# Sparse experts in a 12-stage decoder: early weight loads by a fixed order of blocks, and gate and up products with turned rows stationary

## The chip, the core and the metric

The kernel runs on one core of a Trainium2 chip. The metric is device time in microseconds (us), the median of three runs. Engines: PE (TensorE matmul; PEld is its weight load), DVE (VectorE), ACT (ScalarE), POOL (GpSimd) and SP (SyncE, which issues most transfers).

## What is computed

A decoder of four layers, each with self-attention, cross-attention and a feed-forward part, on x of 4 x 256 tokens by 256 features, each part followed by `x = layernorm(x + part(x))`. The change touches the last part, the feed-forward of layer 3, a mixture of 64 experts of inner width 96, of which every token takes 8:

```python
logits = x @ gate_weight.T                       # 1024 tokens, 64 experts
scores = softmax(logits)
topk_w, topk_idx = top_k(scores, 8)
topk_w = topk_w / sum(topk_w)
# for every (token, chosen expert e):
g = x @ w_gate[e]; u = x @ w_up[e]               # 256 -> 96
out = (silu(g) * u) @ w_down[e]                  # 96 -> 256
y = sum over the 8 of out * topk_w
```

## The kernel before

Rows are kept as X, 128 partitions by 8 tiles of 256 features, and turned as XT. Each of twelve stages loads its weights as one pack into one of two arenas, a stage ahead. Stage 11 is l3_ffn, the function that the change is about. It has four blocks of code; a block ends with a barrier at which every engine, SP too, has to arrive before any goes on.

- `l3f_logits` (through `project`, whose barrier has line L228): TensorE computes the router's logits. SP meanwhile stores X to DRAM as moe_rows (L2378).
- `l3f_route` (L2395): softmax and top 8 on DVE; TensorE ranks tokens within experts. The 8192 chosen pairs are laid into blocks of 128 slots so that each expert has whole blocks, one expert behind the other; 127 blocks are always enough (`blocks = experts - 1 + T * chosen // P`). DVE builds place1 from base and rank (L2419, L2422), then one-hots of the block (in_block, L2436) and of the slot (in_slot, L2437) for each of 8 tiles; ACT scales in_block by the token's number (L2456); TensorE multiplies them to a list of tokens by block and slot (L2476), token_ids. Slots that no token fills get token 0. Each block's expert goes to SP as experts_row; blocks behind the last used one get expert 63.
- `l3f_experts`: for b in 0..126 POOL gathers the block's 128 rows of moe_rows (L2498, a ring of 8), SP reads the block's expert and loads its 320 KB of weights (L2509, L2512; a ring `w_ring` of 6, so load b waits for down(b - 6)) and stores the block's result (L2506). TensorE, in this order in each round: turn(b + 2) (two transposes, L2525), gates(b + 1) (L2536: gate and up, each in two chunks of 128 features, weights stationary, 128 rows moving, f32, two passes a product, so 8 passes), down(b) (L2545, h stationary, the expert's down weights of 256 columns moving, two passes). DVE: copy of the turned rows to xT (L2583), then h = silu * up (L2610). ACT: silu(b) (L2565), then the copy of the result y(b - 1) (L2572), in that order. At b = 8 DVE normalises the scores, and at b = 20, 30 .. 90 it computes one tile of the weights by place, three steps of 512 columns each.
- `l3f_combine`: POOL gathers each token's 8 results (L2632), DVE weighs and adds them (L2649), the layer norm and the store follow.

The gate and up products write bank 2 or 3 with the 96 inner features on partitions, so that h is at once in the form that down needs as its stationary operand.

Of the kernel before, what the change touches and what calls it, by code (L numbers as in the profile page):

```python
# [82 lines left out]
def pieces(stage, a):  # L83
# [62 lines left out]
    if stage == 10:  # L146
        return {}
    return {"router": by_rows(a["L3_ffn_gate_weight"].T), "numbers": everywhere(np.arange(P, dtype=np.float32)),
            "token": np.arange(T, dtype=np.float32).reshape(TILES, P).T,
# [1582 lines left out]
def l2_xattn(k, w):  # L1732
# [12 lines left out]
    with ExitStack() as ctx:  # L1745
# [307 lines left out]
        layernorm_in(k, "l2x_out", rows_out(wp, oT, D), extras=(lambda i: bp,))  # L2053

# [284 lines left out]
def l3_ffn(k, w):  # L2339
# [7 lines left out]
    numbers, token, earlier = w("numbers"), w("token"), w("earlier")  # L2347
    F16 = mybir.dt.float16
    x_ring, w_ring, y_ring = 8, 6, 8
    with ExitStack() as ctx:  # L2350
# [11 lines left out]
        numbers16 = sb("numbers16", [P, P], F16)  # L2362
# [9 lines left out]
        silu, h = sb("silu", [P, 2, P]), sb("h", [P, 2, P])  # L2372
# [3 lines left out]

        def store_rows(sp):
            sp.dma_start(k.moe_rows.rearrange("(i p) d -> p i d", p=P), k.X[:, :, :]).then_inc(rows_stored, 16)  # L2378

        def constants(pool):  # L2380
# [8 lines left out]
                 "scaled", "listed")  # L2389
        (max_ready, exp_ready, kept_ready, ranked, expert_ready, expert_turned, digits_ready, slot_ready, by_block,  # L2390
         scaled_ready, listed) = (k.sem("l3f_" + n) for n in names)
# [3 lines left out]
        with nc.Block("l3f_route") as block_:  # L2395
            @block_.vector
            def _(dve):
# [10 lines left out]
                for i in range(TILES):  # L2408
# [25 lines left out]
                dve.wait_ge(digits_ready, 1)  # L2434
                for i in range(TILES):
                    nc.vector.tensor_tensor(in_block[:, i, :, :], *one_hot(block16, i), ALU.is_equal).then_inc(by_block, 1)  # L2436
                    nc.vector.tensor_tensor(in_slot[:, i, :, :], *one_hot(slot16, i), ALU.is_equal).then_inc(slot_ready, 1)  # L2437
                    if i == 0:
                        step(nc.vector.tensor_scalar(tmp[:, 0, :], ends[:, :], token[:, 0:1], None, ALU.is_le))
                        step(nc.vector.tensor_reduce(expert[:, :], tmp[:, 0, :], AX.X, ALU.add))  # L2440
                        nc.vector.tensor_scalar(expert[:, :], expert[:, :], float(experts - 1), None,
                                                ALU.min).then_inc(expert_ready, 1)
                    if i == 1:
                        dve.wait_ge(expert_turned, 1)
                        nc.vector.tensor_copy(experts_row[:, :], k.bank(3)[:1, :P])
                        nc.vector.tensor_copy(place_ids[:, :, :], places[:, :, :])
                dve.wait_ge(listed, 1)
                nc.vector.tensor_copy(token_ids[:, :], k.bank(2)[:, :P])

            @block_.scalar  # L2450
            def _(act):
                act.wait_ge(max_ready, 1)
                nc.scalar.activation(p[:, :, :], p[:, :, :], ACT.Exp).then_inc(exp_ready, 1)
                for i in range(TILES):
# [30 lines left out]
        names = ("x_turned", "x_copied", "gates_done", "silu_done", "h_done", "down_done", "y_copied", "weighed")  # L2485
        x_turned, x_copied, gates_done, silu_done, h_done, down_done, y_copied, weighed = (
            k.sem("l3f_" + n) for n in names)
        gathered = [k.sem(f"l3f_gathered{n}") for n in range(x_ring)]
        loaded = [k.sem(f"l3f_loaded{n}") for n in range(w_ring)]
        y_stored = [k.sem(f"l3f_y_stored{n}") for n in range(y_ring)]  # L2490
        with nc.Block("l3f_experts") as block_:
# [11 lines left out]
            def _(sp):  # L2503
# [4 lines left out]
                for b in range(blocks):  # L2508
                    e = sp.value_load(experts_row[0:1, b:b + 1], min_val=0, max_val=experts - 1)  # L2509
# [9 lines left out]
            def _(pe):  # L2519
# [9 lines left out]
                def gates(b):  # L2529
# [259 lines left out]
```

## Time and profile before

| | us |
|---|---|
| median of three runs | 2001.31 (2001.13 to 2006.78) |
| profiled execution, device time | 2008.73 |
| its span, first to last instruction | 2006.9 |
| mean granted TensorE clock | 0.83 |
| l3f_logits and l3f_route, 1612.1 to 1655.0 | 42.9 |
| l3f_experts, 1655.0 to 1912 | 257 |
| l3f_combine, 1912 to the end | 95 |

Times in a row count from the span's start. L12 is line 12 of the kernel. A name out<-in is a tile's; what stands in brackets behind a row is the engine's idle time before it and what ended it. SPq and PEq are the sequencers. A transfer's issue is SP's own time, its landing comes later. The granted clock of TensorE is 0.5 or 1.0 of 2.4 GHz.

### The profile page before, as it was taken

The page shows a single profiled execution, that of the slowest core. Times are in us where ns is not written, and L with a number is a line of the kernel's source. Part 1 is how long each engine was busy: PE and PEld are TensorE (multiplying, and loading weights), DVE is VectorE, ACT ScalarE, POOL GpSimd, SP SyncE. Part 2 cuts the span into 40 slices and gives each one's busy share as a digit, 9 for nine tenths or more (in the row PEclk, how much of TensorE's full clock was granted, in tenths as well). Part 3 has the DMA queues.
Part 4 walks back from the last instruction along what each step waited for, and adds up shares of the span by engine and source line. Part 5 has one row for each costly group of instructions (what it writes and reads, how often), then busy time and mean ns, then how long its engine had stood idle before and what let it go on. Part 6 is the DMA issues. An engine that isn't in the chain of part 4 may idle for free. (4 is left out here: it accounts for less than half of the span.)

```text
span 2006.9 us, 25998 instructions
## 1 busy us (share of the span) xinstructions
PE 1532.5 (76%) x8419; PEld 930.6 (46%) x8419; DVE 1180.8 (59%) x2272; ACT 837.7 (42%) x1638; POOL 552.8 (28%) x577
## 2 busy tenths in 40 slices
PE   6899779985267477776899987998997948998700
PEld 4656535554143122245344444335564637887600
DVE  3537642246745799988999984543365463443234
ACT  2237421213624665624999972210463122333200
POOL 0100200212020699944000001111102406554266
PEclk9999889998679699998555558998798958999755
DMA  2100000011000000001333330000000009999833
GB/s 83 42 26 2 2 21 0 25 55 48 1 29 0 0 1 0 0 1 76 61 72 74 73 60 32 1 0 1 1 2 15 1 21 294 341 336 289 227 100 102
DMA packets 117814, 126.19 MB, mean 63 GB/s; under 512 B 75089, under 2 KB 93649, under 8 KB 116273
## 3 DMA queue, kind: packets, MB, share of 16 engines
q1 hardware_dynamic: 108512, 99.48, 16.3%
q0 software_dynamic: 9168, 25.05, 5.0%
q8 instruction: 69, 1.13, 0.2%
q14 instruction: 65, 0.52, 0.1%
HBM read 88.97 MB, written 18.74 MB: 54 GB/s over the span
## 5 line engine op out<-in xcount | busy, mean ns | idle before, releaser
L1638 POOL TENSOR_TENSOR l_drive<-l_area,l_xpad 128x512 f32<-128x512 f32 x128 | 158.4, 1270 | 90.4 <-ACT l_xpad L1656 90.4
L1612 PE MATMUL psum<-l_drive,consts 128*128 128x512 f32 x256 | 136.1, 635 | 37.8 <-DVE l_drive L1703 37.8
L435 POOL TENSOR_TENSOR rstd<-var,minus_half 128x1 f32<-128x1 f32 x96 | 61.1, 637 | 370.0 <-DVE var L406 370.0
L2498 POOL DMA_INDIRECT l3f_rows<-moe_rows,l3f_token_ids x127 | 120.6, 950 | 154.1 <-PE psum L2525 107.3
L2031 ACT ACTIVATE l2x_rings<-psum,l2x_mx,l2x_q_s 128x1024 f32<-128x1024 f32 x128 | 154.2, 1205 | 8.6 <-DVE l2x_mx L2002 6.5
L1988 DVE TENSOR_REDUCE l2x_mx<-psum 128x1 f32<-128x1024 f32 x128 | 155.4, 1215 | 0.9 <-PE psum L1954 0.9
L1697 DVE TENSOR_TENSOR_SCAN l_state<-psum,l_drive 128x512 f32<-128x512 f32 x128 | 152.1, 1208 | 5.0 <-ACT psum L1669 5.0
L2536 PE MATMUL psum<-l3f_xT,l3f_of_expert 128*96 128x128 f32 x1016 | 140.2, 283 | 18.4 <-DMA l3f_of_expert<-in_experts 18.2
L2583 DVE COPY l3f_xT<-psum 128x256 f32<-128x256 f32 x127 | 53.9, 425 | 156.6 <-PE psum L2525 156.2
L1954 PE MATMUL psum<-l2x_kT,l2x_qT 48*128 48x512 bf16 x256 | 129.9, 612 | 14.1 <-ACT l2x_rings L2031 5.8
L354 ACT ACTIVATE XT<-psum 128x256 f32<-128x256 f32 x88 | 33.8, 384 | 242.5 <-PE psum L375 242.5
L2536 PEld LDWEIGHTS psum<-l3f_xT,l3f_of_expert 128*96 128x96 f32 x1016 | 123.6, 170 | 23.0 <-DMA l3f_of_expert<-in_experts 22.6
L425 POOL TENSOR_TENSOR R<-X,arena 128x256 f32<-128x256 f32 x24 | 16.5, 693 | 375.6 <-SPq L358 375.6
L935 DVE TENSOR_REDUCE mx<-psum 128x2 f32<-128x512 f32 (+1 forms) x128 | 79.1, 620 | 64.0 <-PE psum L867 63.1
L1669 ACT ACTIVATE psum<-l_area,l_a_neg 128x510 f32<-128x510 f32 x128 | 87.9, 688 | 46.0 <-DVE l_state L1697 45.6
L2545 PE MATMUL psum<-l3f_of_expert,l3f_h 96*128 96x256 f32 x254 | 89.7, 436 | 6.4 <-DVE l3f_h L2610 6.4
L1612 PEld LDWEIGHTS psum<-l_drive,consts 128*128 128x128 f32 x256 | 44.5, 194 | 105.1 <-DVE l_drive L1703 87.2
L2565 ACT ACTIVATE l3f_silu<-psum 96x128 f32<-96x128 f32 x127 | 34.7, 273 | 129.4 <-PE psum L2536 129.4
L1998 DVE TENSOR_SCALAR l2x_rings<-l2x_rings 128x1024 bf16<-128x1024 f32 x128 | 87.2, 682 | 0.6 <-ACT l2x_rings L2031 0.6
L375 PE MATMUL psum<-consts,X 128*128 128x128 f32 x176 | 41.4, 321 | 45.4 <-DVE X L410 45.4
L1964 PEld LDWEIGHTS psum<-identity_bf,l2x_rings 128*128 128x128 bf16 x512 | 49.5, 138 | 57.1 <-DVE l2x_rings L1998 56.3
L2632 POOL DMA_INDIRECT l3f_rows<-moe_out,l3f_place_ids x64 | 61.8, 966 | 45.0 <-DMA moe_out<-l3f_y_out 26.4
(475 smaller groups left out, 3321.3 us busy)
## 6 DMA issues: line engine op xcount, KB each, us to landing
l3f_of_expert<-in_experts SPq DMA_DIRECT2D x127, 320.0 KB, 5.4
moe_out<-l3f_y_out SPq DMA_DIRECT2D x127, 128.0 KB, 5.5
arena<-in_pack SPq DMA_DIRECT2D x1, 3660.0 KB, 12.3
arena<-in_pack SPq DMA_DIRECT2D x1, 3277.0 KB, 10.5
arena<-in_pack SPq DMA_DIRECT2D x1, 2688.0 KB, 9.9
arena<-in_pack SPq DMA_DIRECT2D x1, 2303.0 KB, 8.4
l3f_rows<-moe_rows,l3f_token_ids POOLq DMA_INDIRECT x127, 5.8
arena<-in_pack SPq DMA_DIRECT2D x1, 1538.0 KB, 6.8
```

The costliest lines, as they stand in the source:

```text
L935: nc.vector.tensor_reduce(mx[:, p % 4, :], two_heads(p), AX.X, ALU.max, negate=True)\
L1612: nc.tensor.matmul(sum_bank(c), k.identity[:, :], drive[:, (4 * i + c) % 8, :], start=n == 0, stop=n == states - 1, skip_group_check=True) ...
L1638: nc.gpsimd.tensor_tensor(drive[:, (4 * i + c) % 8, :], dx[:, c, half * HALF:(half + 1) * HALF], b_copy[:, i % 2, :], ALU.mult).then_inc(d ...
L1669: nc.scalar.activation(decay_bank(c).rearrange("p (b t) -> p b t", b=2)[:, :, 1:], source[:, :, 1:], ACT.Exp, scale=a_neg[:, c, n:n + 1]). ...
L1697: nc.vector.tensor_tensor_scan(state[:, c, :], decay_bank(c), drive[:, (4 * i + c) % 8, :], 0.0, ALU.mult, ALU.add).then_inc(scanned, 1)
L1954: last = nc.tensor.matmul(score_banks(i)[:, half, :], qT[rows, h // 2, tile * P:(tile + 1) * P], kT[rows, h // 2, half * HALF:(half + 1) * ...
L1988: nc.vector.tensor_reduce(mx[:, i % 4, 0:1], score_banks(i), AX.XY, ALU.max, negate=True).then_inc(max_taken, 1)
L1998: nc.vector.tensor_scalar(whole[:, u % 4, :], e[:, u % 3, :], ROUND, -ROUND, ALU.add, ALU.add).then_inc(rounded, 1)
L2031: nc.scalar.activation(e[:, i % 3, :], score_banks(i).rearrange("p b t -> p (b t)"), ACT.Exp, bias=mx[:, i % 4, 1:2], scale=q_s[:, i:i + 1 ...
L2498: nc.gpsimd.indirect_dma_start(rows[:, b % x_ring, :], None, k.moe_rows, bass.IndirectOffsetOnAxis(token_ids[:, b:b + 1], 0)).then_inc(gat ...
L2536: last = nc.tensor.matmul(k.bank(2 + b % 2)[:inter, n * P:(n + 1) * P], wgu[:, b % w_ring, c, n * inter:(n + 1) * inter], xT[:, b % 3, c, ...
L2545: nc.tensor.matmul(k.bank(4 + b % 2)[:, :D], h[:inter, b % 2, :], wd[:inter, b % w_ring, :], start=True, stop=True, skip_group_check=True) ...
```

## The change

1. Blocks get a fixed order: block e is the first block of expert e for e in 0..63, whether or not it is used; blocks 64 to 126 hold what doesn't fit into the first ones, expert by expert. n_blocks counts further blocks only; place1 becomes rank + 128 * (first_block + (rank >= 128) * (base + 63 - first_block)).
2. `w_ring` is 40 instead of 6. The first 40 loads of weights are issued by SP in l3f_logits, behind the store of the rows; in l3f_experts SP loads blocks 40 to 126, each behind down(b - 40), and reads the expert from experts_row from block 64 on only.
3. To make room, the two arenas are given back before the last stage, whose pack gets a buffer of its own, and the semaphores of the second cross-attention are cleared behind it.
4. Slots that no token fills get token p on partition p instead of token 0 (in_block is scaled by token - slot, and p is added at the end), and unused blocks get expert p instead of 63. The scaling of in_block moves from ACT to POOL (a product with from_slot).
5. Gate and up: the turned rows are stationary, the weights of both move, 192 columns, two chunks, two passes each. h then has the rows on partitions; TensorE turns it (turn_h), DVE copies it (copy_h), and down takes hT. The order on TensorE becomes turn(b + 3), gates(b + 2), turn_h(b + 1), down(b); on DVE gated(b + 1), copy_x(b + 3), copy_h(b + 1). ACT's order stays.

```diff
@@ l3_ffn
-    x_ring, w_ring, y_ring = 8, 6, 8
+    x_ring, w_ring, y_ring = 8, 40, 8
         def store_rows(sp):
             sp.dma_start(k.moe_rows.rearrange("(i p) d -> p i d", p=P), k.X[:, :, :]).then_inc(rows_stored, 16)
+            for e in range(w_ring):
+                sp.dma_start(of_expert[:, e, :], k.experts[e]).then_inc(loaded[e], 16)
...
+                step(nc.vector.tensor_scalar(n_blocks[:, :], n_blocks[:, :], -1.0, 0.0, ALU.add, ALU.max))
...
-                step(nc.vector.scalar_tensor_tensor(
-                    place1[:, :, :], base[:, :].unsqueeze(1).broadcast_to([P, TILES, experts]), float(P),
-                    k.bank(0).rearrange("p (i e) -> p i e", i=TILES), ALU.mult, ALU.add))
+                step(nc.vector.tensor_tensor(base[:, :], base[:, :], to_further, ALU.add))
+                by_expert = lambda t: t.unsqueeze(1).broadcast_to([P, TILES, experts])
+                ranks = k.bank(0).rearrange("p (i e) -> p i e", i=TILES)
+                step(nc.vector.scalar_tensor_tensor(place1[:, :, :], ranks, float(P), by_expert(base[:, :]),
+                                                    ALU.is_ge, ALU.mult))
+                step(nc.vector.tensor_tensor(place1[:, :, :], place1[:, :, :], by_expert(first_block), ALU.add))
+                step(nc.vector.scalar_tensor_tensor(place1[:, :, :], place1[:, :, :], float(P), ranks,
+                                                    ALU.mult, ALU.add))
...
+                nc.vector.scalar_tensor_tensor(from_slot[:, :, :], slot16[:, :, :], -1.0,
+                                               token.unsqueeze(2).broadcast_to([P, TILES, chosen]),
+                                               ALU.mult, ALU.add).then_inc(digits_ready, 1)
...
-                nc.vector.tensor_copy(token_ids[:, :], k.bank(2)[:, :P])
+                nc.vector.tensor_scalar(token_ids[:, :], k.bank(2)[:, :P], token[:, 0:1], None, ALU.add)
...
-                    act.wait_ge(by_block, i + 1)
-                    nc.scalar.activation(in_block[:, i, :, :], in_block[:, i, :, :], ACT.Copy,
-                                         scale=token[:, i:i + 1]).then_inc(scaled_ready, 1)
+            def _(pool):
+                pool.wait_ge(digits_ready, 2)
+                    pool.wait_ge(by_block, i + 1)
+                    nc.gpsimd.tensor_tensor(in_block[:, i, :, :], in_block[:, i, :, :],
+                                            from_slot[:, i, :].unsqueeze(2).broadcast_to([P, chosen, P]),
+                                            ALU.mult).then_inc(scaled_ready, 1)
...
-                for b in range(blocks):
-                    e = sp.value_load(experts_row[0:1, b:b + 1], min_val=0, max_val=experts - 1)
+                for b in range(min(w_ring, experts), blocks):
+                    if b == experts:
+                        sp.wait_ge(row_ready, 1)
+                    e = b if b < experts else sp.value_load(experts_row[0:1, b - experts:b - experts + 1], min_val=0,
+                                                            max_val=experts - 1)
...
-                    for n in range(2):
-                        for c in range(DC):
-                            last = nc.tensor.matmul(k.bank(2 + b % 2)[:inter, n * P:(n + 1) * P],
-                                                    wgu[:, b % w_ring, c, n * inter:(n + 1) * inter], xT[:, b % 3, c, :],
-                                                    start=c == 0, stop=c == DC - 1, skip_group_check=True)
+                    for c in range(DC):
+                        last = nc.tensor.matmul(k.bank(2 + b % 2)[:, :2 * inter], xT[:, b % 3, c, :],
+                                                wgu[:, b % w_ring, c, :], start=c == 0, stop=c == DC - 1,
+                                                skip_group_check=True)
...
+                def turn_h(b):
+                    pe.wait_ge(h_done, b + 1)
+                    if b >= 2:
+                        pe.wait_ge(h_copied, b - 1)
+                    nc.tensor.transpose(k.bank(6 + b % 2)[:inter, :P], h[:, b % 2, :],
+                                        k.identity[:, :]).then_inc(h_turned, 1)
...
-                    if b + 2 < blocks:
-                        turn(b + 2)
-                    if b + 1 < blocks:
-                        gates(b + 1)
+                    if b + 3 < blocks:
+                        turn(b + 3)
+                    if b + 2 < blocks:
+                        gates(b + 2)
+                    if b + 1 < blocks:
+                        turn_h(b + 1)
                     down(b)
...
+                def copy_h(b):
+                    dve.wait_ge(h_turned, b + 1)
+                    if b >= 2:
+                        dve.wait_ge(down_done, b - 1)
+                    nc.vector.tensor_copy(hT[:inter, b % 2, :], k.bank(6 + b % 2)[:inter, :P]).then_inc(h_copied, 1)
...
+                    if b + 1 < blocks:
+                        gated(b + 1)
+                    if b + 3 < blocks:
+                        copy_x(b + 3)
+                    if b + 1 < blocks:
+                        copy_h(b + 1)
@@ decoder
+        final_pack = sb("final_pack", [P, packs[STAGES[-1]].shape[1]])
-        arena = [sb("arena0", [P, widest[0]]), sb("arena1", [P, widest[1]])]
+        arena = [k.sb(arenas, f"arena{n}", [P, widest[n]]) for n in range(2)]
...
+            if n + 1 == len(STAGES):
+                arenas.close()
```

## Rows read from the trace of the kernel before

**Rows 1.** Windows of the last stage: stretch, length, engines' busy us (instructions), clock, DMA share, GB/s
```profile
1619.70:1655.00 35.30, 10.84 (x81) 7.80 (x81) 29.86 (x71) 11.09 (x10) 0.00 (x0) 0.50 0.00 0
1655.00:1669.60 14.60, 6.54 (x27) 5.51 (x28) 1.47 (x4) 2.00 (x4) 10.64 (x11) 0.50 0.70 221
1669.60:1830.00 160.40, 152.50 (x1108) 135.93 (x1107) 74.67 (x213) 60.51 (x185) 87.21 (x93) 1.00 1.00 335
1830.00:1898.00 68.00, 51.35 (x307) 43.99 (x306) 15.98 (x52) 16.58 (x51) 22.74 (x24) 0.83 0.95 232
```

**Rows 2.** The chain that ended last, one round: start us, us, what
```profile
1687.32 0.87 PE psum L2536 x8
1688.20 0.53 PE psum L2545 x2
1688.73 0.22 PE psum L2525 x2
```

**Rows 3.** The chain further on, and L2536's passes in a window (PE, PEld, clock, DMA)
```profile
1878.55 14.94 DMA l3f_of_expert<-in_experts
...
1831.40:1898.90 67.50, 32.19 (x200) 27.61 (x201) 0.82 0.94 231
```

**Rows 4.** DMA queue of the gathers, 1700 to 1830, then 1835 to 1895: packets, MB, share
```profile
q0 software_dynamic: 3580, 9.79, 25.8%
...
q0 software_dynamic: 1148, 3.13, 37.2%
```

**Rows 5.** Timeline of SP's issues: start us, us, engine, line, operation, count
```profile
1612.10 0.39 SPq L2378 DMA_DIRECT2D moe_rows<-X  x1
...
1834.67 0.34 SPq L2512 DMA_DIRECT2D l3f_of_expert<-in_experts  x1
...
1838.22 1.88 SPq L2506 DMA_DIRECT2D moe_out<-l3f_y_out  x1
```

**Rows 6.** First step after the router's barrier (timeline), and a wait for SP (waits)
```profile
1619.80 0.69 DVE L2399 TENSOR_REDUCE l3f_mx<-l3f_p 128x8 f32<-128x512 f32 x1 [0.33 <-PEq L228]
...
POOL l_v L1370 <- SPq L228: 13.0, 1, 13.0
```

**Rows 7.** Timeline of DVE in the route
```profile
1631.27 0.69 DVE L2422 SCALAR_TENSOR_TENSOR l3f_place<-l3f_place,l3f_kept 128x512 f32<-128x512 f32 x1
...
1633.61 0.20 DVE L2430 TENSOR_SCALAR l3f_block<-l3f_block 128x64 f32<-128x64 f32 x1
...
1639.65 1.21 DVE L2436 TENSOR_TENSOR l3f_in_block<-l3f_block,l3f_numbers 128x1024 f16<-128x1024 f16 x1
1640.78 1.21 DVE L2437 TENSOR_TENSOR l3f_in_slot<-l3f_slot,l3f_numbers 128x1024 f16<-128x1024 f16 x1
```

**Rows 8.** Groups by form, POOL's products: count | busy us, mean ns | idle before, releaser
```profile
L1638 POOL TENSOR_TENSOR l_drive<-l_area,l_xpad 128x512 f32<-128x512 f32 x128 | 158.4, 1270 | 90.4 <-ACT l_xpad L1656 90.4
...
L1886 POOL TENSOR_TENSOR l2x_vT<-l2x_vT,l2x_v_inv 128x2048 f32<-128x2048 f32 x1 | 3.6, 3601 | 17.7 <-DVE l2x_v_inv L1895 17.7
```

**Rows 9.** Line L1884 (ns min/median/max, first and last start), and timeline of DVE beside it
```profile
L1884 POOL TENSOR_TENSOR l2x_q<-l2x_q,arena x8: 721/1170/1712, 919.1 to 926.7; 128x256 f32<-128x256 f32 x8
...
919.68 1.63 DVE L1909 TENSOR_TENSOR l2x_k<-l2x_k,l2x_k_s 128x1024 f32<-128x1024 f32 x1
```

**Rows 10.** Timeline of one round in the loop's first part
```profile
1689.66 0.70 PE L2545 MATMUL psum<-l3f_of_expert,l3f_h 96*128 96x256 f32 x2
...
1690.39 0.38 ACT L2572 ACTIVATE l3f_y_out<-psum 128x256 f32<-128x256 f32 x1 [0.26 <-PE psum L2545]
...
1690.61 0.42 DVE L2583 COPY l3f_xT<-psum 128x256 f32<-128x256 f32 x1 [1.01 <-PE psum L2525]
...
1690.95 0.27 DVE L2610 TENSOR_TENSOR l3f_h<-l3f_silu,psum 96x128 f32<-96x128 f32 x1
1691.28 0.30 PEld L2545 LDWEIGHTS psum<-l3f_of_expert,l3f_h 96*128 96x128 f32 x2
...
1691.49 0.27 ACT L2565 ACTIVATE l3f_silu<-psum 96x128 f32<-96x128 f32 x1 [0.71 <-PE psum L2536]
```

More of the change, by code:

```diff
@@ L2346, in l3_ffn @@
     router = w("router", DC)
-    numbers, token, earlier = w("numbers"), w("token"), w("earlier")
+    numbers, token_past, earlier = w("numbers"), w("token"), w("earlier")
+    token, past_end = token_past[:, :TILES], token_past[:, TILES:]
+    first_block, to_further = w("first_block"), w("to_further")
     F16 = mybir.dt.float16
-    x_ring, w_ring, y_ring = 8, 6, 8
+    x_ring, w_ring, y_ring = 8, 40, 8
     with ExitStack() as ctx:
@@ L2371, in l3_ffn @@
         wd = of_expert[:, :, DC * 2 * inter:]
-        silu, h = sb("silu", [P, 2, P]), sb("h", [P, 2, P])
+        silu, h, hT = sb("silu", [P, 2, inter]), sb("h", [P, 2, inter]), sb("hT", [P, 2, P])
         y_out, y = sb("y_out", [P, y_ring, D]), sb("y", [P, TILES, D])
         rows_stored = k.sem("l3f_rows_stored")
+        loaded = [k.sem(f"l3f_loaded{n}") for n in range(w_ring)]
         def store_rows(sp):
             sp.dma_start(k.moe_rows.rearrange("(i p) d -> p i d", p=P), k.X[:, :, :]).then_inc(rows_stored, 16)
+            for e in range(w_ring):
+                sp.dma_start(of_expert[:, e, :], k.experts[e]).then_inc(loaded[e], 16)
         def constants(pool):
@@ L2388, in l3_ffn @@
         names = ("max", "exp", "kept", "ranked", "expert", "expert_turned", "block_ready", "slot_ready", "by_block",
-                 "scaled", "listed")
+                 "scaled", "listed", "row_ready")
         (max_ready, exp_ready, kept_ready, ranked, expert_ready, expert_turned, digits_ready, slot_ready, by_block,
-         scaled_ready, listed) = (k.sem("l3f_" + n) for n in names)
+         scaled_ready, listed, row_ready) = (k.sem("l3f_" + n) for n in names)
         spread = lambda t: t.unsqueeze(2).broadcast_to([P, TILES, experts])
@@ L2440, in _ @@
                         step(nc.vector.tensor_reduce(expert[:, :], tmp[:, 0, :], AX.X, ALU.add))
-                        nc.vector.tensor_scalar(expert[:, :], expert[:, :], float(experts - 1), None,
-                                                ALU.min).then_inc(expert_ready, 1)
+                        step(nc.vector.tensor_scalar(unused[:, :], expert[:, :], float(experts), None, ALU.is_equal))
+                        nc.vector.scalar_tensor_tensor(expert[:, :], unused[:, :], past_end, expert[:, :],
+                                                       ALU.mult, ALU.add).then_inc(expert_ready, 1)
                     if i == 1:
                         dve.wait_ge(expert_turned, 1)
-                        nc.vector.tensor_copy(experts_row[:, :], k.bank(3)[:1, :P])
+                        nc.vector.tensor_copy(experts_row[:, :], k.bank(3)[:1, :P]).then_inc(row_ready, 1)
                         nc.vector.tensor_copy(place_ids[:, :, :], places[:, :, :])
                 dve.wait_ge(listed, 1)
-                nc.vector.tensor_copy(token_ids[:, :], k.bank(2)[:, :P])
+                nc.vector.tensor_scalar(token_ids[:, :], k.bank(2)[:, :P], token[:, 0:1], None, ALU.add)
             @block_.scalar
@@ L2483, in _ @@
                 last.then_inc(listed, 1)
-        names = ("x_turned", "x_copied", "gates_done", "silu_done", "h_done", "down_done", "y_copied", "weighed")
-        x_turned, x_copied, gates_done, silu_done, h_done, down_done, y_copied, weighed = (
+        names = ("x_turned", "x_copied", "gates_done", "silu_done", "h_done", "h_turned", "h_copied", "down_done",
+                 "y_copied", "weighed")
+        x_turned, x_copied, gates_done, silu_done, h_done, h_turned, h_copied, down_done, y_copied, weighed = (
             k.sem("l3f_" + n) for n in names)
         gathered = [k.sem(f"l3f_gathered{n}") for n in range(x_ring)]
-        loaded = [k.sem(f"l3f_loaded{n}") for n in range(w_ring)]
         y_stored = [k.sem(f"l3f_y_stored{n}") for n in range(y_ring)]
@@ L2707, in decoder @@
         k.identity_bf, k.ones = sb("identity_bf", [P, P], BF16), sb("ones", [P, P])
-        widest = [max([packs[s].shape[1] for s in STAGES[n::2] if s in packs] + [1]) for n in range(2)]
-        arena = [sb("arena0", [P, widest[0]]), sb("arena1", [P, widest[1]])]
+        final_pack = sb("final_pack", [P, packs[STAGES[-1]].shape[1]])
+        widest = [max([packs[s].shape[1] for s in STAGES[:-1][n::2] if s in packs] + [1]) for n in range(2)]
+        arenas = ExitStack()
+        arena = [k.sb(arenas, f"arena{n}", [P, widest[n]]) for n in range(2)]
+        home = lambda n: final_pack if n + 1 == len(STAGES) else arena[n % 2]
         loaded = [k.sem("arena0_loaded"), k.sem("arena1_loaded")]
@@ L2720, in load @@
             width = packs[stage].shape[1]
-            eng.dma_start(arena[n % 2][:, :width], packs[stage]).then_inc(loaded[n % 2], 16)
+            eng.dma_start(home(n)[:, :width], packs[stage]).then_inc(loaded[n % 2], 16)
         first, later = k.sem("inputs_loaded"), k.sem("context_loaded")
```

42 lines of the change are left out of this document (27 added, 15 removed).

## The prediction

> **What bounds the kernel now.** I read the stretches of the last stage first. Its expert loop runs at the full clock from 1669.6 to 1830 with PE busy 152.5 of 160.4 us and the DMA share at 1.00; from 1830 to 1898 PE is busy 51 of 68 us at a DMA share of 0.95 while the rate falls from 335 to 232 GB/s [rows 1]. The loop therefore has two bounds, one after the other.
>
> In the first part the chain that ended last is TensorE alone: gates 0.87, down 0.53, turn 0.22, together 1.62 us a block [rows 2]. In the second part 200 gate passes, 8 a block, so 25 blocks, take 67.5 us where 25 x 1.62 is 40.5: 27 us are lost. The chain names loads of l3f_of_expert there, one of 14.94 us [rows 3] (three such, with 8.91 and 13.70). The cause is in the gathers' queue: q0 takes 25.8% of 130 us for 3580 packets, then 37.2% of 60 us for 1148 packets [rows 4]; times 16 engines that is 0.15 us and 0.31 us a packet. What changes there is that the blocks are empty: every unused slot gathers row 0.
>
> The router and the route before the loop (1612 to 1655) run at half clock, with DMA idle from 1619.7 [rows 1]. That is the idle time into which the change puts 40 loads.
>
> **Part A, the 40 early loads.** They are issued by SP inside the block l3f_logits, after the store of the rows. SP reaches that store at 1612.10 [rows 5], and the block's barrier let DVE start at 1619.80 [rows 6]. That SP counts at such a barrier is shown too: l_v at L1370 waited 13.0 us for SP at the same line L228 [rows 6]. So what SP's issues take beyond 7 us is added to everything behind.
> An issue that meets no queue is 0.34 us [rows 5], 0.38 with its gap: 40 x 0.38 = 15 us, to 1627.7, +8 us. But an issue can be held: when the DMA engines were slow, SP's issues took up to 1.88 us [rows 5], though the y they wait for was ready long before and SP had nothing else to do. SP was then paced by the transfers, with no more under way than the six loads of the ring and the stores between them. 40 loads of 320 KB are 13.1 MB; if seven (2.3 MB) may stand in the queue when the last is issued, 10.8 MB have to be gone first, 32 us at the 335 GB/s of [rows 1]. With 2.4 us to the first byte and 3 us for the store before them, SP is done near 1650, +30; loads alone should run no slower than the mixture, so I take **+29**. Bounds: +8 (never held) and +36 (held to the last landing).
> The Trainium skill ("DMA: Bandwidth & Descriptors", Rules for kernel authors) says to issue a DMA early, compute, and wait late, since the setup overlaps. By that rule part A would be about the issue time alone and the sum below some 21 us lower; the row of 1.88 us speaks against it, as the loads' issue here stands in front of a barrier.
>
> **Part B, the route.** DVE gets two more steps over 512 columns at 0.69 and about three of 64 at 0.20 [rows 7]: 2.0 us, all on the path. The scaling of in_block by token moves from ScalarE, where it hid behind DVE's next one-hot, to POOL. A POOL product of 512 columns is 1.27 us and one of 2048 is 3.60 [rows 8]; between them 1024 columns give 2.05, eight of them 16.4 us. DVE's sixteen one-hots are 1.13 apart [rows 7], 18.1 us, both inputs in SBUF. Side by side the two would cost 2 to 3 us more than before. But here they don't run side by side: POOL's products at L1884 need 0.72 us and took up to 1.71 beside such DVE products, and the DVE product itself took 1.63 [rows 9]: one stands until the other ends. So the eight tiles cost 18.1 + 16.4 instead of 18.1. I take 16.4 + 2.0 = **+18** (bounds +3, and +22 at 2.5 us a POOL product).
> The Trainium skill ("SBUF — State Buffer", Who interferes with whom) states this as a rule: a VectorE instruction with two SBUF inputs and a GpSimd one that reads SBUF lock each other out for the whole instruction. The rows of L1884 agree; without it the sum would be 15 us lower.
>
> **Part C, the expert loop.** Four terms.
> C1, the start. The loop needed 14.6 us at half clock before its steady part [rows 1], with loads and gathers landing together. Loads are there now; three gathers, turns and two gates still stand ahead of the first round. Bounds 0 and -5, I take **-2**.
> C2, the period. TensorE's work shrinks: passes of 128 columns are 0.87 / 8 = 0.109 apart [rows 2], so four of 192 columns are 0.65, the turn of h 0.11, turn 0.22, down 0.43 (0.53 less the 0.10 below): 1.41 us. But the order closes a ring through every engine. ScalarE copies y(b) before it does silu(b+2), and TensorE turns h(b+2) before it does down(b+1). So from down(b) to down(b+1) there lie, by [rows 10]: both passes of down to the end, 0.70 less 0.10 of weights loaded late, 0.60; to ScalarE 0.03; y 0.38, of which the last 0.08 overlap the next instruction (as h's start at 1690.95 overlaps the copy of 0.42 from 1690.61), 0.30; silu 0.27 for 128 columns, 0.25 for 96; to DVE 0.03; h 0.25 likewise; to TensorE 0.05 (1691.23 to 1691.28); the weights of h, not to be loaded ahead, 0.10; its turn 0.11. Sum **1.72 us** (bounds 1.62 if the late weights and one hand-over hide, 1.80). Behind the new wait for h stands down(b+1), and with it y(b+1). Against 1.62 that is 126 x 0.10 = **+13**. The new copy of hT (about 0.27 on DVE) lies in DVE's slack. DMA moves 0.59 MB a block while loads last (87 blocks), 1.76 us at the 335 GB/s of [rows 1], a rate with slow gathers in it; so it is near the bound without being it (at 1.76 it would add 3 us).
> C3, the stalls. Empty slots now gather row p in lane p, and empty blocks load different experts: the 27 us of [rows 3] go, **-27**. Next in line there is the same ring.
> C4, the weights by place. Nine times DVE inserts some 2 us (three steps of 0.69, [rows 7]) into the loop. They delay h, which is now in the ring; the copy of hT takes 0.3 of the free time that covered part of them: 9 x 0.3, **+3**.
> Sum C = -13 (bounds -27 and 0). The combine stage keeps its gathers; the semaphores cleared behind the second cross-attention and the final pack's own buffer I cost at nothing, bounded by 1 us.
>
> **Sum.** 29 + 18 - 13 = +34 on the profiled execution's span of 2006.9 us, 2041; its device time was 2008.7, 7 us over the median of the runs, 2001.3. From the median: **2035 us**. About 0.3%, 6 us, is what a measurement can tell from no change.
>
> **Rivals.** (1) The ring doesn't bind and TensorE does, at 1.41: C = -2 - 27 + 1 - 126 x 0.21 = -54, the total -7, 1994 us, and lower with (2) or (3). For it: TensorE is the only chain today [rows 2]. Against it: every link of the ring has a row and the order is fixed in the program. It decides at the period where C reaches -47, 1.47 us. Chance 0.13.
> (2) SP's issues are never held: A = +8, total +13, 2014 us. For it: most issues are 0.34 even in the loop. Chance 0.14.
> (3) POOL and DVE don't lock each other out for these f16 products: B = +3, total +19, 2020 us. Chance 0.14.
> (4) The change doesn't do what it says of the empty blocks, the gathers stay slow since all empty blocks share the same 128 rows: +27, 2062 us. The rows can't show it. Chance 0.04.
> (5) The waits in the ring bring TensorE to half clock: 2.8 us a block, far over 2100. The ring keeps it busy 1.41 of 1.72, and it kept 1.00 through nine insertions of 2 us [rows 1]. Chance 0.02.
> The forecast has 0.53.
>
> **How the numbers follow.** Faster by over 6 us: half of (1) alone and most of it together with (2) or (3), and what I haven't seen, 0.14. Within 6 us: the rest of (1), (2) with a good loop, 0.12. Slower: 0.74. The range takes in the bounds of A, B and C around 2035 and reaches down through (3) and (2) to where (1) begins: 2000 to 2048; about 0.12 lies below and 0.07 above.
>
> **What would show it.** SP's issues in the block l3f_logits over 0.5 us after the first ones, and DVE's first step of the route near 1648 instead of 1619.8, waiting for SP (A). POOL's products of in_block over 2.5 us, DVE's one-hots stretched, the route 53 us long (B). Blocks 1.72 apart, TensorE idle before the turn of h, waiting for l3f_h (C2). No load named in the chain after the start, gather packets even to the end (C3). Wrong in A if the barrier comes near 1628; in C2 if blocks come closer than 1.6.

## The result and the profile after

The changed kernel takes 2032.32 us in the median (2027.94 to 2036.05), the kernel before 2004.05 in the runs beside it; the ratio is 1.013, 95% interval 1.009 to 1.017. It is slower by 27 us by that ratio, with an interval of some 19 to 35.

Two things must be taken apart before the profiles are compared. The profiled execution of after has a span of 2026.1 us, 19.2 more than that of before, but it reached the store of the rows 10.2 us earlier (1601.87 against 1612.10), in code that, but for the cleared semaphores, is the same in both. The two windows below (columns as in [rows 1]) show where: between 1420 and 1450 TensorE was granted 0.60 in the profiled execution of before and 1.00 in that of after. First that of before:

```profile
1420.00:1450.00 30.00, 28.03 (x167) 16.37 (x168) 12.63 (x25) 13.18 (x35) 0.00 (x0) 0.60 0.01 2
```

The same stretch of after:

```profile
1420.00:1450.00 30.00, 28.93 (x302) 18.07 (x302) 18.44 (x40) 21.49 (x60) 0.00 (x0) 1.00 0.01 2
```

So only the last stage is compared, from the store of the rows on. Its parts are read from the first and last instructions of their lines: the store's issue, DVE's first step of the route, the end of the step that writes token_ids, the end of the last copy of y, the end. "Before again" is the kernel before in a second profiled execution (experiment 11).

| us | before | before again | after | after less before |
|---|---|---|---|---|
| store to the first step of the route (A) | 7.70 | 7.70 | 28.19 | +20.5 |
| route (B) | 35.08 | 35.05 | 50.79 | +15.7 |
| expert loop (C) | 256.44 | 257.76 | 243.76 | -12.7 or -14.0 |
| combine | 95.61 | 101.52 | 101.53 | +5.9 or 0 |
| sum | 394.83 | 402.03 | 424.27 | +29.4 or +22.2 |

The windows of after that answer to [rows 1]:

```profile
1601.80:1630.00 28.20, 7.06 (x32) 6.90 (x32) 0.90 (x4) 0.90 (x4) 0.68 (x3) 0.50 0.99 367
1630.00:1680.90 50.90, 10.82 (x81) 7.78 (x81) 43.70 (x77) 1.91 (x2) 22.37 (x8) 0.50 0.20 75
1680.90:1708.50 27.60, 17.72 (x67) 14.36 (x68) 6.67 (x22) 4.41 (x13) 15.89 (x17) 0.65 0.50 142
1708.50:1830.00 121.50, 109.49 (x601) 83.32 (x602) 72.47 (x222) 34.97 (x134) 62.79 (x67) 1.00 0.97 325
1830.00:1924.60 94.60, 87.97 (x478) 66.05 (x476) 50.67 (x166) 28.81 (x110) 41.57 (x44) 1.00 0.60 195
```

In the first row the engines do 7 us of work and wait out the rest, while the DMA engines move 367 GB/s. In the second DVE is busy 43.7 us against 29.9 in [rows 1], and POOL 22.4 where it had nothing to do. The last row has no falling off at the end of the loop.

Part A, the timeline of SP and of DVE in after, to be read beside [rows 5, 6]. The second and third row are the same 40 issues seen in two windows: the first twenty take 11.21 us, all 40 take 27.30.

```profile
1601.87 0.39 SPq L2387 DMA_DIRECT2D moe_rows<-X  x1
1602.31 27.30 SPq L2389 DMA_DIRECT2D l3f_of_expert<-in_experts  x40
...
1602.31 11.21 SPq L2389 DMA_DIRECT2D l3f_of_expert<-in_experts  x20
...
1630.06 0.69 DVE L2410 TENSOR_REDUCE l3f_mx<-l3f_p 128x8 f32<-128x512 f32 x1 [20.83 <-PEq L231]
```

SP is done at 1629.61, DVE starts 0.45 us later, after 20.83 us without work. (The single issues are mostly 0.47 us apart up to the twentieth and 0.73 behind it, with two of 1.79; the last load landed at 1640.7.)

Part B, the timeline of DVE and POOL in the route of after:

```profile
1660.48 1.21 DVE L2457 TENSOR_TENSOR l3f_in_slot<-l3f_slot,l3f_numbers 128x1024 f16<-128x1024 f16 x1
1661.61 2.91 DVE L2456 TENSOR_TENSOR l3f_in_block<-l3f_block,l3f_numbers 128x1024 f16<-128x1024 f16 x1
1664.44 1.21 DVE L2457 TENSOR_TENSOR l3f_in_slot<-l3f_slot,l3f_numbers 128x1024 f16<-128x1024 f16 x1
...
1660.63 2.81 POOL L2481 TENSOR_TENSOR l3f_in_block<-l3f_in_block,l3f_from_slot 128x1024 f16<-128x1024 f16 x1 [1.16 <-DVE l3f_in_block L2456]
```

A tile takes 3.96 us, where two one-hots alone take 2.26 [rows 7]; the one-hot of in_block takes 2.91 instead of 1.21.

Part C, the timeline of one round of after, beside [rows 10]:

```profile
1759.80 0.62 PE L2580 MATMUL psum<-l3f_of_expert,l3f_hT 96*128 96x256 f32 x2
1760.46 0.38 ACT L2611 ACTIVATE l3f_y_out<-psum 128x256 f32<-128x256 f32 x1 [1.15 <-issue]
1760.74 0.24 ACT L2604 ACTIVATE l3f_silu<-psum 128x96 f32<-128x96 f32 x1
1761.02 0.25 DVE L2645 TENSOR_TENSOR l3f_h<-l3f_silu,psum 128x96 f32<-128x96 f32 x1 [0.73 <-ACT l3f_silu L2604]
1761.33 0.31 PE L2573 MATMUL psum<-consts,l3f_h 128*96 128x128 f32 x1
1761.48 0.62 PE L2580 MATMUL psum<-l3f_of_expert,l3f_hT 96*128 96x256 f32 x2
```

This is the ring that the prediction describes: down, y, silu, h, the turn of h, and the next down 1.68 us after the first. The waits of after from 1700 to 1920 name no load any more, and the gathers' queue, a row of the DMA view from 1860 to 1900, takes 0.261 x 16 x 40 / 1143 = 0.15 us a packet, where it took 0.31 before [rows 4]:

```profile
q0 software_dynamic: 1143, 3.11, 26.1%
```

### The profile page after: what moved, and what is told of

The parts are those of the page before. It is cut to its first block and busy times, and to the rows that moved or that the text cites. A ratio compares the mean times of both kernels' runs of the same rounds, so it can differ in the third digit from the quotient of the medians.

```text
span 2026.1 us, 25302 instructions
## 1 busy us (share of the span) xinstructions
PE 1514.3 (75%) x8038; PEld 892.5 (44%) x8038; DVE 1227.5 (61%) x2405; ACT 811.4 (40%) x1630; POOL 574.3 (28%) x585
## 5 line engine op out<-in xcount | busy, mean ns | idle before, releaser
L2611 ACT ACTIVATE l3f_y_out<-psum 128x256 f32<-128x256 f32 x127 | 48.7, 383 | 167.2 <-issue 105.8
L2564 PE MATMUL psum<-l3f_of_expert,l3f_xT 128*128 128x192 f32 x508 | 106.8, 334 | 0.8 <-issue 0.8
L2645 DVE TENSOR_TENSOR l3f_h<-l3f_silu,psum 128x96 f32<-128x96 f32 x127 | 32.2, 254 | 87.9 <-ACT l3f_silu L2604 82.7
L2564 PEld LDWEIGHTS psum<-l3f_of_expert,l3f_xT 128*128 128x128 f32 x508 | 82.3, 196 | 1.1 <-issue 1.1
L2580 PE MATMUL psum<-l3f_of_expert,l3f_hT 96*128 96x256 f32 x254 | 80.0, 397 | 0.0
## 6 DMA issues: line engine op xcount, KB each, us to landing
arena<-in_pack SPq DMA_DIRECT2D x1, 3660.0 KB, 12.7
arena<-in_pack SPq DMA_DIRECT2D x1, 2688.0 KB, 10.2
```

The lines of the kernel that those rows point to most:

```text
L2564: last = nc.tensor.matmul(k.bank(2 + b % 2)[:, :2 * inter], xT[:, b % 3, c, :], wgu[:, b % w_ring, c, :], start=c == 0, stop=c == DC - 1, ...
L2580: nc.tensor.matmul(k.bank(4 + b % 2)[:, :D], hT[:inter, b % 2, :], wd[:inter, b % w_ring, :], start=True, stop=True, skip_group_check=True ...
```

## The experiments

The ratios are against the kernel before in runs on the same chip. They carry the spread of the stages ahead, some 10 us, so each experiment is read from its own last stage first; there A and the route repeat within 0.1 us where nothing of them was changed, and the changed kernel's loop within 1 us (243.3 to 244.0). The loop of the kernel before took 256.4, 257.8 and, with one small step more in the route (experiment 12), 259.7 us. Experiments 4 to 6 and 9 to 13 are one execution each, 1 to 3 ten, 8 four. The numbers are those of the labels; there is no 7.

**1. The early loads out of the barrier.**

```diff
         def store_rows(sp):
             sp.dma_start(k.moe_rows..., k.X[:, :, :]).then_inc(rows_stored, 16)
-            for e in range(w_ring):
-                sp.dma_start(of_expert[:, e, :], k.experts[e]).then_inc(loaded[e], 16)
...
         with nc.Block("l3f_route") as block_:
+            @block_.sync
+            def _(sp):
+                for e in range(w_ring):
+                    sp.dma_start(of_expert[:, e, :], k.experts[e]).then_inc(loaded[e], 16)
```

> The 40 early loads are issued by SP in the block l3f_route instead of l3f_logits; nothing else differs from the changed kernel. Theory (SP's issues hold the barrier of l3f_logits): DVE's first step of the route comes 7.7 us after the store's issue, as in the kernel before, instead of 28.2; SP's 27 us of issues lie beside the 51 us of the route; the time falls by 20.5 us, from 2032 to about 2012. Rival 1 (the loads' traffic itself slows the router and the route, wherever they are issued): the route, 50.8 us now, grows by some of the 20, and the gain is under 10 us. Rival 2 (the first rounds have to wait for loads that now land 8 us later): the start of the loop, 10.3 us from the token ids to the gates of block 2, grows.

Its timeline of SP and DVE:

```profile
1602.51 0.39 SPq L2387 DMA_DIRECT2D moe_rows<-X  x1
1610.15 26.12 SPq L2408 DMA_DIRECT2D l3f_of_expert<-in_experts  x40
...
1610.20 0.69 DVE L2413 TENSOR_REDUCE l3f_mx<-l3f_p 128x8 f32<-128x512 f32 x1 [0.33 <-PEq L231]
```

DVE starts 7.69 us after the store. SP's issues take 26.1 us (27.3 in the changed kernel), now beside a route of 50.78 us, and the loop is 244.0. The ratio to the kernel before is 0.997 (0.996 to 0.999). So the whole of A is the barrier behind the issues; the traffic costs the route nothing that shows, and the loop doesn't notice that the loads come later.

**2. in_block scaled by ScalarE.**

```diff
-            def _(pool):
-                pool.wait_ge(digits_ready, 2)
+                act.wait_ge(digits_ready, 2)
                 for i in range(TILES):
-                    pool.wait_ge(by_block, i + 1)
-                    nc.gpsimd.tensor_tensor(in_block[:, i, :, :], in_block[:, i, :, :], from_slot[:, i, :]..., ALU.mult)
+                    act.wait_ge(by_block, i + 1)
+                    for n in range(chosen):
+                        last = nc.scalar.activation(in_block[:, i, n, :], in_block[:, i, n, :], ACT.Copy,
+                                                    scale=from_slot[:, i, n:n + 1])
```

> The scaling of in_block by from_slot goes from POOL to ScalarE, in 64 steps of 128 columns with one scale a partition (from_slot in f32). Theory (POOL's products and DVE's one-hots lock each other out): DVE's one-hots of in_block fall from 2.91 us to 1.21, the route from 50.8 to about 37.5 (35.1 as before and 2 to 2.5 for the added DVE steps), the time by 13 us to about 2019. Rival (no lock, the eight tiles are simply as long as the POOL products plus what they wait for, and ScalarE's 64 small steps at about 0.25 us are 16 us too): a gain of 0 to 6 us, and the one-hots are still stretched.

Its groups of DVE in the route (count | busy us, mean ns):

```profile
L2456 DVE TENSOR_TENSOR l3f_in_block<-l3f_block,l3f_numbers 128x1024 f16<-128x1024 f16 x8 | 9.7, 1210 | 0.0
```

The one-hots are back at 1.21 us and the route is 39.06 instead of 50.79 us. It is not the hoped 37.5: ScalarE needs about 2.4 us a tile for eight small steps, more than the 2.26 of the two one-hots, and with one step a tile (experiment 5) the route is 37.39. The ratio is 1.004 (1.000 to 1.008), where the changed kernel had 1.013.

**3. silu ahead of y.**

```diff
-                for b in range(blocks + 1):
+                for b in range(blocks + 2):
                     if b < blocks:
                         ... silu(b)
-                    if b:
-                        n = b - 1
+                    if b >= 2:
+                        n = b - 2
                         ... copy of y(n)
```

> ScalarE does silu(b + 2) ahead of the copy of y(b) instead of behind it, so the ring from down(b) over y, silu, h and the turn of h back to down(b + 1) is cut; nothing else differs. Theory (that ring sets the period of 1.68 us): the period falls to TensorE's own work, 1.41 to 1.50 us, from the seventh block to the last; 119 x 0.18 to 0.27, a gain of 21 to 32 us, to 2000 to 2011. Rival (the transfers set it: the DMA share is 0.97 at 331 GB/s from 1750 to 1830): the period stays at 1.62 to 1.68 while weights are loaded, up to about block 87, and falls to 1.45 only behind: 40 x 0.23, a gain of 9 us, to 2023.

A round in its timeline:

```profile
1780.83 0.60 PE L2580 MATMUL psum<-l3f_of_expert,l3f_hT 96*128 96x256 f32 x2
1780.92 0.25 ACT L2604 ACTIVATE l3f_silu<-psum 128x96 f32<-128x96 f32 x1 [0.49 <-issue]
...
1781.46 0.38 ACT L2611 ACTIVATE l3f_y_out<-psum 128x256 f32<-128x256 f32 x1 [0.29 <-PE psum L2580]
...
1782.24 0.60 PE L2580 MATMUL psum<-l3f_of_expert,l3f_hT 96*128 96x256 f32 x2
```

The period is 1.42 us (median), TensorE's own work, also while weights are loaded: the ring set the 1.68. But the loop fell by 16.7 us only, to 227.07, not by 21 to 32. From block 8 to block 126 the shorter period is worth 118 x 0.2585 = 30.5 us, and 15.6 come back as single stalls: 9.5 of them in the nine insertions of DVE, which cost 22.2 us in all instead of 12.7. A round has less idle time to hide them, which is argued and not shown by itself, and a round behind one can run at half clock, which the rows show. The gates at 1773.10 below stand behind such an insertion, after TensorE had no work for 1.59 us; the granted clock is 0.50 from there to 1774.60, and they take 1.49 us instead of 0.81:

```profile
1771.90 0.31 PE L2573 MATMUL psum<-consts,l3f_h 128*96 128x128 f32 x1 [1.59 <-issue]
...
1773.10 1.49 PE L2564 MATMUL psum<-l3f_of_expert,l3f_xT 128*128 128x192 f32 x4
```

The ratio is 0.998 (0.994 to 1.002).

**4. POOL's products without DVE beside them.**

```diff
                 for i in range(TILES):
-                    pool.wait_ge(by_block, i + 1)
+                    pool.wait_ge(by_block, TILES if i else 1)
+                    pool.wait_ge(slot_ready, TILES if i else 1)
```

> POOL's products of in_block for tiles 1 to 7 wait until DVE has made all sixteen one-hots, so that the two engines no longer run side by side there. Theory (lock): a product alone takes about 1.72 us instead of 2.81 (what is left of a round of 3.97 us when the two one-hots of 1.13 are taken off), DVE's one-hots all take 1.21, and the route keeps its length of 50.8 us within 2 us, since side by side never saved anything. Rival (a product takes 2.81 us by itself, and DVE is only slowed by waiting): seven products of 2.81 behind the one-hots make the route 57 to 59 us.

Its groups of POOL and DVE in the route:

```profile
L2482 POOL TENSOR_TENSOR l3f_in_block<-l3f_in_block,l3f_from_slot 128x1024 f16<-128x1024 f16 x8 | 14.9, 1896 | 62.9 <-DVE l3f_in_slot L2457 62.9
...
L2456 DVE TENSOR_TENSOR l3f_in_block<-l3f_block,l3f_numbers 128x1024 f16<-128x1024 f16 x8 | 9.7, 1208 | 0.0
```

A product alone takes 1.89 us, a one-hot alone 1.21, and the route is 51.78 us, 1 us longer than with both side by side. Running them together saved next to nothing.

**5. Row 0 again in the changed kernel.**

```diff
-                    nc.gpsimd.tensor_tensor(in_block[:, i, :, :], in_block[:, i, :, :], from_slot[:, i, :]..., ALU.mult)
+                    nc.scalar.activation(in_block[:, i, :, :], in_block[:, i, :, :], ACT.Copy, scale=token[:, i:i + 1])
...
-                nc.vector.tensor_scalar(token_ids[:, :], k.bank(2)[:, :P], token[:, 0:1], None, ALU.add)
+                nc.vector.tensor_copy(token_ids[:, :], k.bank(2)[:, :P])
```

> The changed kernel with the empty slots back on row 0: in_block is scaled by token on ScalarE, one step a tile, and p is not added to the token ids, as in the kernel before. Unused blocks keep their spread experts. Theory (it is the gathers of one row that slowed the second part of the loop before): the stalls come back behind block 95, some 27 us, the loop grows from 243.8 to about 270 us, and a gather's packet of a nearly empty block takes twice as long as one of a full block. Rival (the loads of one expert's weights by all unused blocks slowed it): the loop stays at 244 us. The route has no POOL product beside DVE and falls from 50.8 to 37 to 38 us in either case, by the same lock as before, against 39.1 with ScalarE's 64 small steps.

The gathers are slow again, 0.759 x 16 x 40 / 977 = 0.50 us a packet from 1865 to 1905:

```profile
q0 software_dynamic: 977, 2.69, 75.9%
```

But the loop stays at 243.91 us. My theory fell here: slow gathers alone stall nothing in this kernel. (The route, 37.39 us with one ScalarE step a tile, came as expected.)

**6. Spread rows alone, in the kernel before.** The edit is that of experiment 2 with the step that makes from_slot, and `token[:, 0:1]` added to token_ids; nothing else of the change.

> The kernel before with one part of the change alone: empty slots gather row p in lane p (in_block scaled by from_slot on ScalarE in 64 steps, p added to the token ids); the ring of 6, the order of the blocks, expert 63 in unused blocks and the gate and up products are as before. Theory (the gathers of row 0 are the cause of the stalls): the loop falls from 256.4 to about 230 us, the route grows by 3 to 4 us, the sum of the last stage falls from 394.8 to about 372. Rival (the repeated loads of expert 63, or the loop's ring of six loads, are the cause): the loop stays within 5 us of 256.

The loop falls from 256.44 to 232.65 us, with the route only 1.8 us longer and not 3 to 4, and the packets of the gathers from 1821 to 1857 take 0.230 x 16 x 36 / 1023 = 0.13 us:

```profile
q0 software_dynamic: 1023, 2.79, 23.0%
```

So in the kernel before the gathers of one row were the cause, although expert 63 was still loaded again and again. The last stage is 378.7 us with a combine of 101.5, the time of the single run 1978.02 against 2015.93 for the kernel before beside it.

**8. The repairs together.** The edits of 1 to 3, and the insertions taken out of the loop:

```diff
-                    if b == 8:
-                        normalise()
-                    elif b >= 20 and b % 10 == 0 and b // 10 - 2 < TILES:
-                        weights_by_place(b // 10 - 2)
...
+                normalise()
+                weights_by_place(0)
                 for i in range(TILES):
                     for n in range(chosen):
                         add_row(chosen * i + n)
+                        if n == 4 and i + 1 < TILES:
+                            weights_by_place(i + 1)
```

> The changed kernel with four repairs: the early loads issued in l3f_route, in_block scaled by ScalarE in 64 steps, silu(b + 2) ahead of the copy of y(b), and the normalising and the weights by place moved from the loop to DVE's idle time in l3f_combine. Sum by the runs so far: barrier 7.7, route 39.1, loop 227.1 less 19 to 24 for the nine insertions, combine 101.5, together 351 to 356 us from the store to the end against 394.8 in the kernel before and 424.3 in the changed one; about 1960 us, faster than before by 2%. Rival (the transfers bind: with 0.59 MB a block and a DMA share of 1.0 in the stretch with loads, the insertions cost nothing there): the loop falls by 3 to 5 us only, the time is about 1980.

The last stage is 7.70 + 39.06 + 216.59 + 100.68 = 364.0 us, the ratio to the kernel before 0.978 (0.974 to 0.983): faster than both kernels. The loop is 10.5 us shorter than in experiment 3, between the two expectations, and the last stage is 8 us over the upper end of the sum expected. Of some 19 us that its rounds take over the period of 1.42, 16 lie ahead of block 96; in its waits from 1686 to 1875 (us in total, times, longest) ScalarE waits for the stores of y, which the waits of after don't have at all:

```profile
ACT l3f_y_out L2612 <- DMA moe_out<-l3f_y_out: 27.4, 22, 2.4
```

**9. The same with `w_ring = 8`**, eight early loads instead of 40.

> As the kernel with the four repairs, but with w_ring = 8: eight early loads, the other 119 inside the loop. Theory (once the ring through ScalarE is cut, the transfers bind in the stretch with loads, and each load taken out of the loop is worth its 0.33 MB at 345 GB/s, 0.95 us): the loop is 20 to 30 us longer than with 40 early loads. Rival (TensorE binds either way, as it did in the kernel before with a ring of six): the loop is the same within 5 us, and the early loads bring nothing but the start.

The loop is 218.48 us, 1.9 more. The theory of 20 to 30 us fails and the rival holds: beyond eight, the early loads bring 2 us at most. The single run took 1970.57 us.

**10. Row 0 put back into that**, by the edit of experiment 5.

> The kernel with the four repairs and w_ring = 8, with the empty slots back on row 0 (in_block scaled by token in one step a tile, no p added). Theory (a stall needs both: the slow gathers of one row, and loads of weights in the same blocks that are late because of them; 40 early loads take the second away, spread rows the first): behind block 95 the loads are in the loop again, the stalls come back, and the loop grows from 218.5 to 240 to 250 us. Rival (the slow gathers never held anything but the ring of six in the kernel before): the loop stays within 4 us of 218.5. The route falls from 39.1 to about 37.4.

The loop grows to 249.70 us, by 31. The gathers' packets from 1820 to 1870 take 0.441 x 16 x 50 / 942 = 0.37 us, and the waits from 1813 to 1893 name the loads:

```profile
q0 software_dynamic: 942, 2.58, 44.1%
```

```profile
PEld psum L2562 <- DMA l3f_of_expert<-in_experts: 25.4, 16, 3.9
```

In experiment 9, with the same loads and spread rows, that wait was 5.8 us from 1813 to 1865. So a stall of this size needs both, slow gathers and loads among them that are wanted soon.

**11 and 12. The combine.** Experiment 11 is the kernel before, unchanged; experiment 12 has one small step more:

```diff
+                step(nc.vector.tensor_scalar(base[:, :], base[:, :], 1.0, None, ALU.mult))
                 for i in range(TILES):
                     last = nc.vector.max(places1[:, i, :], place1[:, i, :])
```

> The kernel before, unchanged, profiled once more. The combine took 95.6 us in its profile and 100.7 to 101.6 in each of the nine other kernels, one of which changes nothing behind the route but the rows of empty slots. Theory (the length of the combine goes with the program): 95.6 us again, no row's step held. Rival (it goes with the execution): a value near 101.5, DVE held from the 51st row on.

> The kernel before with one small DVE step more in the route (base multiplied by 1, 64 columns, 0.23 us). Theory (it matters where DVE's instructions of the combine lie, not what the change does): the combine takes 101.5 us and DVE is held from the 51st row on. Rival: 95.6 us as before.

The combine of the unchanged kernel is 101.52 us this time, that of the other 101.65. Its waits of DVE from 1960 to 1995:

```profile
DVE l3f_y L2649 <- remote: 9.1, 5, 2.3
...
DVE mv L2656 <- remote: 1.9, 1, 1.9
```

So the 5.9 us between the two first profiles go with the execution, since the unchanged kernel shows them too. The theory of experiment 11 falls, and with it what experiment 12 could have shown. DVE is held from about the 51st row on by something that the trace doesn't name; what it is stays open.

**13. Twenty early loads.** `w_ring = 20` in the changed kernel.

> The changed kernel with w_ring = 20: twenty early loads in l3f_logits instead of 40. Theory (SP's issues are held by the transfers once about twenty loads are issued, and go 0.47 us apart until then): SP is done near 1602.3 + 12 in the changed kernel's time, DVE's first step of the route comes 12 to 13 us behind the store's issue instead of 28.2, and the last stage is 15 to 16 us shorter; the loop keeps its 244 us within 2, since the ring through ScalarE sets it. Rival 1 (an issue takes 0.68 us whatever is queued): 14.5 us. Rival 2 (the loads beyond twenty bring something): the loop is 3 us or more longer.

```profile
1608.41 0.39 SPq L2387 DMA_DIRECT2D moe_rows<-X  x1
1608.85 11.27 SPq L2389 DMA_DIRECT2D l3f_of_expert<-in_experts  x20
...
1620.57 0.69 DVE L2410 TENSOR_REDUCE l3f_mx<-l3f_p 128x8 f32<-128x512 f32 x1 [4.80 <-PEq L231]
```

The timeline has the first step of the route 12.16 us after the store, the loop 243.64 us. Half the loads cost 4.5 us at the barrier, the other half 16, and the second half brings the loop nothing.

## Why the prediction came out right

The time of 2032.3 lies near the forecast of 2035, and A, B and the ring of C work as forecast, but not every term has its size. That the two times lie within 3 us is in part luck: the last stage cost a third less than forecast, and the 2004 of the kernel before beside it is 3 us above the 2001 from which the forecast counted.

**A, +29 forecast, +20.5 measured.** The mechanism is shown by experiment 1, to the microsecond. Mis-sized is what may stand in the queue when the last load is issued: I took seven loads, from the ring of the kernel before, and 335 GB/s, from a mixture with gathers. The loads alone ran at 396 GB/s from 1610 on (bytes of the records in steps of 5 us), and the last one landed 11 us after its issue, which at that rate is 13 loads. No run shows the 2.4 us to the first byte: the store's first packet moved 0.92 us after its issue, in before and in after. The row of 1.88 us [rows 5] showed that an issue can be held, not from which depth; the issues of after and experiment 13 do. The rule that the prediction cites from the Trainium skill ("DMA: Bandwidth & Descriptors", Rules for kernel authors), to issue early and wait late, holds where the issuing engine is free, as in experiment 1.

**B, +18 forecast, +15.7 measured.** The added steps of DVE cost 2.1 (14.39 us from the route's first step to the first one-hot before, 16.46 after), forecast 2.0. The rest, 13.6 against 16.4, is the lock: a product alone takes 1.89 us, not the interpolated 2.05, and 0.19 of it hid in each tile. Experiments 2 and 4 show the lock from both sides. The rule that the prediction cites from the Trainium skill ("SBUF — State Buffer", Who interferes with whom) agrees with 2.81 beside DVE against 1.89 alone.

**C, -13 forecast, -12.7 measured, by errors that cancel.** (It is -14.0 against the loop of experiment 11, -15.9 against that of 12; the terms below are against the first profile.) C1, the start: -2 forecast; block 8 began its gates 28.4 us after the token ids instead of 24.5, +3.9 (experiments 11 and 12 have 26.2 and 27.7, so +0.7 to +3.9). The loads were there, but ScalarE stood still for 5.9 us in the first rounds, for a cause that the trace doesn't name (waits of after from 1700 on):

```profile
ACT l3f_y_out L2611 <- remote: 5.9, 1, 5.9
```

This isn't one execution's accident: ScalarE is held there for 4.5 to 6.6 us in nine of the ten profiles of kernels with the change, and in the four of the kernel before and its variants never for over 1.8 us.

C2, the ring: 1.72 forecast, 1.675 measured; 118 x 0.049 = +5.8 instead of +13. Order and links are as forecast, and experiment 3 shows that the ring and nothing else held the period over 1.42. C4, the insertions: +2.9, forecast +3. C3, the stalls: what the rounds from block 96 on take over the period falls from 26.9 to 0.7 us, -26.2, forecast -27. The end of the loop, +1.7, I had not counted: behind the last gates there stands the whole chain. With 0.7 for a stall elsewhere that did not return, 3.9 + 5.8 + 2.9 - 26.2 + 1.7 - 0.7 = -12.6.

C3 was right in size and right for the kernel before (experiment 6), but it names only one of two remedies that each suffice. With all weights of the last blocks loaded long before, row 0 did no harm (experiment 5), so the early loads took the same 26 us away without the spread rows. That the stall needs gathers and loads together is what experiment 10 shows.

**The rest.** 20.5 + 15.7 - 12.7 = +23.5 is what the change costs, +22.2 against experiment 11; the forecast was +34. The combine gave +5.9 in the profile, which experiment 11 takes out again. The 28 us between the medians are some 5 more; that is within what the stages ahead do, but no run says where they lie. Of the rivals, (1) TensorE at 1.41 is what experiment 3 makes of the kernel, not what it is; (2) no issue held is refuted by the issues of after, (3) no lock by experiment 4, (4) slow gathers of shared rows by the 0.15 us a packet in after, and (5), a loop at half clock, by its 1.00 from 1708 to 1924.

## What to carry to other kernels

Before transfers are issued early, look at what stands behind the issuing engine: here the same 40 issues cost 20 us ahead of a barrier and nothing beside a long stretch of other work, and those beyond the first eight brought 2 us at most. When an operation is moved to an idle engine, look whether another engine is held while it runs; a product of 1.89 us on POOL held each of DVE's one-hots beside it for 1.70 us. When a chain through several engines gets one more link, write down the order on each engine and sum the ring: one exchange of two instructions on ScalarE took the period from 1.68 to 1.42 us.

## What the runs showed of the chip that was not expected

- Transfers of 320 KB from SP: about twenty were issued 0.47 us apart, then one in 0.80 us on average ((27.30 - 11.21) / 20), about the pace at which they were moved (0.83 us at 396 GB/s).
- A gather of one and the same row cost 0.50 us a packet without loads beside it (experiment 5) and 0.31 to 0.37 among loads, against 0.13 to 0.15 for 128 different rows, also when many blocks share those 128.
- Beside a POOL product, some DVE steps with one tensor as input were held too: the copy of place_ids took 1.68 us (0.17 before) and the comparison of ends with token 1.88 (0.25 before). Others weren't: in experiment 4 a reduction (0.22 us) and a comparison of one column (0.15) ran beside a product at their usual length. In the groups of after:

```profile
L2459 DVE TENSOR_SCALAR l3f_tmp<-l3f_ends,final_pack 128x64 f32<-128x64 f32 x1 | 1.9, 1884 | 0.0
```

- DVE was held in the combine of every profile but the first, with 100.4 to 101.7 us for the stage instead of 95.6, and ScalarE for 4.5 to 6.6 us at the start of the changed loop in nine profiles of ten, with nothing in the records that they waited for. Neither is explained.
